# First mixture of experts by row tiles of the chosen experts, shared expert by 16 tiles, and a score pass in the mixture's tail

### What is the reference?

```python
def _L1_ffn_ref(x, gate_w, gate_b, w1, b1, w3, b3, w2, b2, sw1, sb1, sw3, sb3, sw2, sb2):
    D, H, E, K = 128, 176, 8, 2
    def _expert(x, w1, b1, w3, b3, w2, b2):
        h = jax.nn.silu((x @ w1 + b1) * (x @ w3 + b3))
        return h @ w2 + b2
    xf = x.reshape(-1, D)
    scores = jax.nn.softmax(xf @ gate_w.T, axis=-1)
    _, idx = lax.top_k(scores + gate_b, K)
    w = jnp.take_along_axis(scores, idx, axis=-1)
    rw = jnp.zeros((T, E)).at[jnp.arange(T)[:, None], idx].add(w)
    h = jax.nn.silu((jnp.einsum('td,edh->teh', xf, w1) + b1) * (jnp.einsum('td,edh->teh', xf, w3) + b3))
    oe = jnp.einsum('teh,ehd->ted', h, w2) + b2
    y = jnp.einsum('te,ted->td', rw, oe)
    z = _expert(xf, sw1, sb1, sw3, sb3, sw2, sb2)
    return (y + z).reshape(shape)

...
x = _layernorm(x + _L1_attn_ref(...))
x = _layernorm(x + _L1_ffn_ref(...))
x = _layernorm(x + _L2_attn_ref(...))
x = _layernorm(x + _L2_ffn_ref(...))   # grouped-query attention, then 8 experts of width 256, two per token
```

### Which lines change?

The first mixture runs through the code of the second one (`routed_pe`, `routed_act`, `routed_dve`, `routed_pool`, `routed_sp` with p = L1_MOE). Its tiles come in the order 23 routed, 8 shared, 23 routed, 8 shared; shared tiles read XT as it stands and leave their sum with X in ZX. The hidden biases are added by a second product with three bfloat16 rows; VectorE copies one half of the hidden values out of the bank and multiplies, ScalarE takes the silu. The gates of three blocks, their ranks, slots and scatters lie in the attention of layer 1. All 11 score passes of the first unit of the next attention lie in the first mixture's tail (before: beside the chunks of its last block), three of them in the second mixture's. The add of epsilon moves from GpSimd to VectorE's copy of the variance.

```diff
+ROUTED = (L1_MOE, L2_MOE)
...
+SUM_TILE, STATS_TILE = {L1_MOE: {36: 0, 48: 1}, L2_MOE: {31: 0, 43: 1}}, {L1_MOE: {37: 0, 49: 1}, L2_MOE: {32: 0, 44: 1}}
+NORM_TILE, XT_TILE = {L1_MOE: {40: 0, 55: 1}, L2_MOE: {35: 0}}, {L1_MOE: {41: 0, 56: 1}, L2_MOE: {36: 0}}
+PE_PREP_TILE = {L1_MOE: {42: 0, 43: 1, 44: 2, 45: 3, 46: 4}, L2_MOE: {37: 0, 38: 1, 39: 2}}
+ACT_PREP_TILE = {L1_MOE: {44: ["q0"], 46: ["q1", "v"], 47: ["k0"], 49: ["k1"]}, L2_MOE: {37: ["q"], 38: ["k"], 40: ["q1"], 42: ["k1"]}}
+FIRST_S_TILE = {L1_MOE: {53: [0], 54: [1], 55: [2], 56: [3], 57: [4], 58: [5, 6], 59: [7], 60: [8, 9], 61: [10]}, L2_MOE: {44: [0], 45: [1, 2]}}
+GATHER_FIRST = {L1_MOE: (4, 8), L2_MOE: (2, 5)}
+LEFT_S = {1: [], 3: list(range(3, 11))}
...
+HIDDEN = {L1_MOE: 176, L2_MOE: 256}
+SLAB = {p: 2 * n + 2 * P for p, n in HIDDEN.items()}
...
+def quads_of(p):
+    routed = [[(p, g, i, min(4, SLOT_TILES - i)) for i in range(0, SLOT_TILES, 4)] for g in range(GROUPS)]
+    shared = [(p, None, b, NT) for b in range(NB)]
+    if p == L1_MOE:
+        return routed[0] + shared[0:2] + routed[1] + shared[2:4]
+    return routed[0] + routed[1]
...
             def rstd(idx):
 
                 wait(var_ready, idx + 1)
-                g.tensor_scalar(VE[:, :], MS2[:, :], eps, 1.0, ALU.add, ALU.mult)
-                pool.drain()
-                g.tensor_tensor(RSTD[:, :], VE[:, :], neg_half[:, :], ALU.pow).then_inc(rstd_ready, 1)
+                g.tensor_tensor(RSTD[:, :], MS2[:, :], neg_half[:, :], ALU.pow).then_inc(rstd_ready, 1)
...
+                        else:
+                            act.wait_ge(half_ready, n + 1)
+                            at_least(act, ht_ready, k - 1)
+                            a.activation(HH[k % 2 * 2 + j][:, 0:h], GATED_HALF[n % 3], ACT.Silu).then_inc(hh_ready, 1)
...
+                        else:
+                            dve.wait_ge(up_ready, n + 1)
+                            at_least(dve, hh_ready, n - 2)
+                            v.tensor_copy(GATED_HALF[3 + n % 2], up_to[:, 0:h])
+                            dve.drain()
+                            v.tensor_tensor(GATED_HALF[n % 3], up_to[:, h:2 * h], GATED_HALF[3 + n % 2], ALU.mult).then_inc(half_ready, 1)
...
+                    if p == L1_MOE:
+                        at_least(pe, half_ready, n - 2)
+                        mm(to[:, 0:2 * h], rows, w, start=True, stop=False)
+                        mm(to[:, 0:2 * h], ones_bf[0:PARTS, :], bias, start=False, stop=True).then_inc(up_ready, 1)
+                    else:
+                        at_least(pe, hh_ready, n - 2)
+                        mm(to[:, 0:2 * h], rows, w, start=True, stop=True).then_inc(up_ready, 1)
...
             attention_pe(0)
-            moe_pe(L1_MOE)
+            routed_pe(L1_MOE)
             attention_pe(1)
             attention_pe(2)
             routed_pe(L2_MOE)
```

More of the change, by code:

```diff
@@ L223, in tiles_through @@
[L223 to L235, removed]
+GROUP_QUADS = -(-SLOT_TILES // 4)
+HIDDEN = {L1_MOE: 176, L2_MOE: 256}
+HID2 = max(HIDDEN.values())
+SLAB = {p: 2 * n + 2 * P for p, n in HIDDEN.items()}
+W2_ROWS = {L1_MOE: (P, HIDDEN[L1_MOE] + 1 - P), L2_MOE: (P, P)}
+BIAS_COLS = 25
+def quads_of(p):
[4 more added lines that the diff above has]
+    return routed[0] + routed[1]
@@ new lines, with is_routed, group_no @@
+QUAD = [q for p in ROUTED for q in quads_of(p)]
+ROUTED_NO = [sum(x[1] is not None for x in QUAD[:q]) for q in range(len(QUAD) + 1)]
+PAIR_TILES = [min(2, QUAD[k // 2][3] - k % 2 * 2) for k in range(2 * len(QUAD))]
+FIRST_TILE = [sum(PAIR_TILES[:k]) for k in range(len(PAIR_TILES) + 1)]
+PAIRS_OF = {p: [k for k in range(len(PAIR_TILES)) if QUAD[k // 2][0] == p] for p in ROUTED}
+TILE_BASE = {p: FIRST_TILE[PAIRS_OF[p][0]] for p in ROUTED}
+def is_routed(q):
+    return QUAD[q][1] is not None
+def group_no(q):
+    return ROUTED.index(QUAD[q][0]) * GROUPS + QUAD[q][1]
@@ new lines, in part_no, with flushed, run_at, tile_of @@
+def part_no(p, b):
+    return ROUTED.index(p) * NB + b
+def flushed(k):
+    p = QUAD[k // 2][0]
+    return k == PAIRS_OF[p][-1] or p == L2_MOE and k % 2 == 1 and QUAD[k // 2 + 1][1] != QUAD[k // 2][1]
+def run_at(k):
+    n = 0
+    while k > PAIRS_OF[QUAD[k // 2][0]][0] and not flushed(k - 1):
+        k, n = k - 1, n + 1
+    return n
+def tile_of(n):
+    k = max(k for k in range(len(PAIR_TILES)) if FIRST_TILE[k] <= n)
+    return k // 2, k % 2 * 2 + n - FIRST_TILE[k]
+def rows_landed(rq):
+    counts = [x[3] for x in QUAD if x[1] is not None]
+    return 16 * sum(counts[j] for j in range(rq % 2, rq + 1, 2))
@@ L450, in build @@
         FMV = sb("FMV", [P, NT, 2])
-        FMS, FVE, FRSTD = (sb(n, [P, NT]) for n in ("FMS", "FVE", "FRSTD"))
+        FMS, FRSTD = (sb(n, [P, NT]) for n in ("FMS", "FRSTD"))
         qa = sb("qa", [P, 2, 8])
@@ L570, in prep_bank, with gate_tiles, gate_bank @@
             return bank[6]
[L572 to L584, removed]
+        def gate_tiles(b):
+            return slice(b * NT, (b + 1) * NT)
+        def gate_bank(b):
+            return bank[7 if is_last(b) else 6]
         def starts_chain(L):
@@ L685, in load_shift, with routed_sp @@
                                  MSB[g % 2][i * GH:(i + 1) * GH, :]).then_inc(shift_landed[g % 2], 16)
+            def routed_sp(p):
+                for q, (layer, group, at, n) in enumerate(QUAD):
+                    if layer != p or not is_routed(q):
+                        continue
+                    rq = ROUTED_NO[q]
+                    if at == 0:
+                        sp.wait_ge(tiles_ready, group_no(q) + 1)
+                        sp.wait_ge(scattered[group], 16 * 2 * GROUP_TILES * (ROUTED.index(p) + 1))
+                    at_least(sp, xs_t, rq - 1)
+                    for j in range(n):
+                        row = sp.value_load(row_at[0:1, group, at + j:at + j + 1], min_val=0, max_val=(E * GROUP_TILES - 1) * P)
+                        sp.dma_start(XSB[rq % 2][:, j, :], slots_x[group][bass.ds(row, P), :]).then_inc(xs_landed[rq % 2], 16)
             def attention_sp(L):
@@ L715, in _ @@
             attention_sp(0)
+            sp.wait_ge(hidden_split, 1)
+            for i in range(PARTS):
+                sp.dma_start(bias_parts[i:i + 1, :].rearrange("o (a b) -> o a b", b=BIAS_COLS), bias_split3[:, i, :]).then_inc(ld_m1, 16)
+            routed_sp(L1_MOE)
             attention_sp(1)
@@ L913, in unit @@
                         shift(*ahead)
-                    if L == 2:
-                        for part, first, end in SCATTER_BESIDE.get((b, gg), ()):
-                            scatter(L2_MOE, part, range(first, end))
-                    if L == 3 and is_first(b) and gg == 1:
+                    if L in ROUTE:
+                        for part, first, end in ROUTE[L]["scatter"].get((b, gg), ()):
+                            scatter(FEEDS[L], part, range(first, end))
+                    if p - 1 in ROUTED and is_first(b) and gg == 1:
                         gather(p - 1, 3)
-                    if L == 3 and is_first(b) and gg == 3:
+                    if p - 1 in ROUTED and is_first(b) and gg == 3:
                         post_save(p - 1, 3)
@@ L946, in scatter @@
+            def scatter(p, b, some=range(2 * NT)):
+                group = b // GROUP_BLOCKS
+                before = LAYERS[BEFORE[p]]["phase"]
+                rows = XG if p == L2_MOE else tiles(X[:, :], NB * NT)
+                pool.wait_ge(slots_ready, part_no(p, b) + 1)
                 pool.wait_ge(zeroed, 16 * GROUPS)
+                if p == L1_MOE:
+                    pool.wait_ge(x_saved, post_index(before, b) + 1)
                 for n in some:
-                    at, k = group * GROUP_TILES + first + n // 2, n % 2
+                    at, k = b * NT + n // 2, n % 2
@@ new lines, in slots_out @@
+                    a.activation(YSB[rq % 2][:, 0:n, :], tiles(bank[4][:, :])[:, 0:n, :], ACT.Copy).then_inc(ys_ready, 1)
+                    act.wait_ge(ys_ready, rq + 1)
+                    act.dma_start(slots_y[group][at * P:(at + n) * P, :].rearrange("(t p) c -> p t c", p=P),
+                                  YSB[rq % 2][:, 0:n, :]).then_inc(ys_stored[rq % 2], 16)
+                for k in PAIRS_OF[p]:
+                    if run_at(k) == 0:
+                        slots_t(k // 2)
+                    for j in range(PAIR_TILES[k]):
+                        n = FIRST_TILE[k] + j
+                        r = n - TILE_BASE[p]
+                        if p == L2_MOE:
+                            act.wait_ge(up_ready, n + 1)
+                            at_least(act, hh_ready, n - 2)
+                            a.activation(AS[n % 3][:, 0:h], bank[UP_BANKS[n % 3]][:, 0:h], ACT.Silu).then_inc(half_ready, 1)
+                        else:
+                            act.wait_ge(half_ready, n + 1)
+                            at_least(act, ht_ready, k - 1)
+                            a.activation(HH[k % 2 * 2 + j][:, 0:h], GATED_HALF[n % 3], ACT.Silu).then_inc(hh_ready, 1)
```

(150 more changed lines are left out.)

835 lines of the change are left out of this document (280 added, 555 removed).

### What did one profiled run look like?

One profiled execution on the slowest core, in us unless ns is written; L12 is line 12 of the kernel. 1 busy time (PEld: TensorE's weight loads), 2 busy tenths in 40 slices (PEclk: granted clock), 3 DMA queues, 4 the chain that ended last, 5 costly groups with the idle time before them and its releaser, 6 DMA issues.

```text
span 1340.4 us, 23695 instructions
## 1 busy us (share of the span) xinstructions
PE 1125.3 (84%) x7662; PEld 587.4 (44%) x7750; DVE 872.6 (65%) x2409; ACT 699.6 (52%) x1289; POOL 338.0 (25%) x635
## 2 busy tenths in 40 slices
PE   3346899999898999889999999987878677999886
PEld 1222223323355566445545555553544433555445
DVE  5877778687455546767687787773323366678746
ACT  2221676777653344456566666655444344666643
POOL 3332211210020020213313332325022444222112
PEclk7575999999999999999999999998888888999999
DMA  9623323311000030133332412211122421221001
GB/s 284 251 83 99 107 55 103 111 37 37 2 0 1 1 110 16 45 105 104 93 104 69 174 39 78 66 47 50 37 77 68 117 72 51 68 78 48 3 1 32
DMA packets 83810, 98.01 MB, mean 73 GB/s; under 512 B 7435, under 2 KB 71796, under 8 KB 83450
## 3 DMA queue, kind: packets, MB, share of 16 engines
q1 hardware_dynamic: 75562, 89.30, 21.1%
q0 software_dynamic: 2048, 4.20, 1.0%
q10 hardware_dynamic: 6080, 3.02, 0.8%
HBM read 50.38 MB, written 45.22 MB: 71 GB/s over the span
## 4 chain that ended last, share of the span: by engine, by line
PE 53%; issue 16%; DVE 11%; POOL 5%; ACT 5%; DMA 3%; DVEq 2%; another core or an unknown queue 1%; POOLq 1%; SPq 1%; ACTq 0%
PE bank L2047 10%; PE bank L2032 10%; PE bank L2016 9%; PE bank L1997 3%; PE bank L2324 3%; PE bank L2325 3%; PE bank L2337 3%; DVE masked_scores L1494 3%; PE bank L2034 3%; DMA KS<-scr_k 2%; DVE M L1497 2%; PE bank L2238 2%; PE bank L1929 1%; DVE N L1325 1%
## 5 line engine op out<-in xcount | busy, mean ns | idle before, releaser
L1146 ACT ACTIVATE PT<-bank 128x512 f32<-128x512 f32 (+1 forms) x784 | 426.2, 568 | 291.9 <-PE bank L2034 205.5
L2016 PE MATMUL bank<-KS,QS 125*128 125x512 bf16 (+3 forms) x1024 | 311.2, 333 | 38.9 <-DVE M L1494 11.5
L1497 DVE TENSOR_REDUCE M<-bank 128x1 f32<-128x512 f32 (+2 forms) x400 | 257.7, 685 | 94.6 <-PE bank L2016 50.4
L2032 PE MATMUL bank<-QS,KS 128*128 128x256 bf16 (+1 forms) x953 | 279.8, 322 | 20.7 <-ACT PT L1146 14.2
L1494 DVE CUSTOM_DVE_ANT_0 masked_scores<-bank,maskw 128x384 bf16<-128x384 f32 (+1 forms) x384 | 229.2, 622 | 94.2 <-PE bank L2016 80.3
L2047 PE MATMUL bank<-PT,VA 128*32 128x512 f32 (+3 forms) x2048 | 214.5, 491 | 6.8 <-ACT PT L1146 3.3
L2032 PEld LDWEIGHTS bank<-QS,KS 128*128 128x128 bf16 x1024 | 100.2, 99 | 238.5 <-ACT PT L1146 155.5
L2034 PE MATMUL bank<-identb,maskw 128*128 128x128 bf16 x768 | 150.0, 222 | 17.2 <-DMA QS<-MSB 9.4
L2016 PEld LDWEIGHTS bank<-KS,QS 125*128 125x128 bf16 x1024 | 101.6, 100 | 111.7 <-DVE M L1497 27.3
L867 POOL CAST MS<-M 128x16 bf16<-128x16 f32 x64 | 12.7, 198 | 320.9 <-DVE M L1497 320.9
L2034 PEld LDWEIGHTS bank<-identb,maskw 128*128 128x128 bf16 x768 | 76.2, 99 | 21.8 <-issue 8.0
(11 more groups left out here) (285 smaller groups left out, 1671.0 us busy)
## 6 DMA issues: line engine op xcount, KB each, us to landing
scr_q<-PQ SPq DMA_DIRECT2D x48, 384.0 KB, 3.2
QS<-scr_q SPq DMA_DIRECT2D x64, 288.0 KB
scr_k<-PK SPq DMA_DIRECT2D x24, 384.0 KB, 3.3
KS<-scr_k SPq DMA_DIRECT2D x32, 288.0 KB
slots_x<-S SPq DMA_DIRECT2D x2, 4096.0 KB, 30.0
QS<-MSB SPq DMA_DIRECT2D x192, 4.0 KB
MW<-in_m_w SPq DMA_DIRECT2D x1, 3072.0 KB, 13.9
S<-slots_x SPq DMA_DIRECT2D x46, 64.0 KB
```

The lines of the kernel that those rows point to most:

```text
L1146: a.activation(PT[kt % 2][:, js[0]:js[-1] + 1, q0:T], tiles(bank[st_bank(L, g, i)][:, 0:w * len(js)], len(js)), ACT.Exp, scale=c["scale"]) ...
L1497: v.tensor_reduce(M[g % 2][:, t * GH + js[0]:t * GH + js[-1] + 1], tiles(src[:, 0:kl * len(js)], len(js)), AX_X, ALU.max, negate=True).the ...
L2016: r = mm(s, QS[0:ROWS_SHIFT, g * GH + j, t * P:(t + 1) * P], KS[0:ROWS_SHIFT, kv_slot(L, g, j), 0:kl], start=True, stop=not by_pe)
L2032: r = mm(s, KS[:, kv_slot(L, g, j), kt * P:(kt + 1) * P], QS[:, g * GH + j, T - w:T], start=True, stop=not causal)
```

### How long did it take before?

| what | value |
| --- | --- |
| median of 3 runs | 1341.96 us (1337.59 to 1344.83) |
| profiled execution, its own time | 1342.45 us |
| span of the profile | 1340.4 us |
| granted clock, mean | 0.933 |
| PE busy | 1125.3 us (84%) |
| DVE busy | 872.6 us (65%) |
| ACT busy | 699.6 us (52%) |
| POOL busy | 338.0 us (25%) |

### Faster or slower?

The kernel now needs 4.2% more time.

The kernel after takes 1398.45 us, median of 10 runs (1389.07 to 1409.93), beside 1340.43 us before (1337.07 to 1345.85, 10 runs): ratio 1.0424, 95% interval 1.0392 to 1.0456. It is slower. The profiled execution took 1399.28 us, its span is 1397.5 us, the mean granted clock 0.897 (before 0.933).

What follows compares the result with a forecast made beforehand. TensorE was taken to set the pace in the first mixture. 1342 - 20 (mixture) + 4 (handover) - 8 (second tail, normalizations) = 1318 us, lowered to 1314 us for narrower products; range 1286 to 1337 us.

Steps and rivals of the forecast that it cites:

- TensorE sets the pace in the first mixture: First mixture, kernel before: TensorE busy 42.71 of 45 us at full clock, while VectorE and ScalarE have slack.
- the price of a tile: First mixture: 46 routed tiles at 2.35 us, 108 us, and 16 shared at 2.0 us, 32 us, from the second mixture.
- 6 us for extra work: First mixture: about 6 us for preparation and score passes that now wait inside the tail.
- the 20 us that were forecast: First mixture: routed and shared tiles take 146 us against 166 us for the dense chunks, 20 us less.
- The levels of both mixtures: First mixture's whole time: 166 us with dense chunks before, 146 us with routed and shared tiles after.
- the narrower products pull this down a little: First mixture's tiles: products of 352 columns, not 512, lower the forecast from 1318 to 1314 us.
- The 16 down products: First mixture before: each of 52 dense chunks issues two 512-column products and 16 down products; a chunk costs 3.2 us.
- the longer chain (copy, product, silu) and late stacks: First mixture: chain and late score-pass stacks stall TensorE, 2.8 us a tile, 174 us; kernel about 1352 us; slower 0.07.
- routing work during the first attention is off TensorE's path: Attention ahead of the first mixture: the routing work moved there adds nothing to the time.
- The handover to the next attention: Behind the first mixture: hands over as the second does, gathers on GpSimd, first unit's score passes done; 4 us charged.
- The 8 us to be given back: Second mixture's tail and every normalization: earlier score passes and the dropped GpSimd step give back about 8 us, an estimate.

### Why was the prediction wrong?

The forecast was 1314 us (1286 to 1337) from 1342; the kernel took 1398 us, 4.2% more than before. The main cause: the new tile changes, within every pair of tiles, between products of 128 rows and products of 49 rows. With the 49-row products (and the transposes that feed them) padded with zeros to 128 rows, and nothing else changed, the kernel took 1358.0 us, 40 us less. The changes cost and not the short product: with the same products merely reordered, so that half of the changes fall away, it took 1373.5 us. The second cause, about 22 us, is the routing work in the attention ahead of the mixture, which the forecast had put at nothing.

- That TensorE sets the pace in the first mixture was right, before and after: it was busy 166.0 of 176.0 us before and 188.7 of 205.0 us after. But the mean granted clock of the mixture fell from 0.99 to 0.76.
- The step that failed most is the price of a tile. It was carried over from the second mixture (2.35 us routed, 2.0 us shared, 140 us for 62 tiles, with 6 us for extra work 146 us); measured were 205.0 us, 3.31 us a tile. The second mixture's products all have 128 rows, so its rows could not hold this cost. The new hidden width, 176 and a bias row, leaves a second chunk of 49 rows: the down products of a pair of tiles took 1.57 us at full clock where the second mixture's took 0.89 us. Over 31 pairs that is 21 us at full clock. Padding returned 40 us of the mixture's time (205.0 to 164.9 us); the other 19 us fit the granted clock, whose mean over the mixture was 0.89 with the padding; this split is worked out, not measured by itself, and why the clock is lower with mixed rows was not tried.
- With the 3-row bias product padded as well, so that all rows of a tile were alike, the mixture took 157.5 us. That is 18.5 us less than the dense one's 176.0 us, near the 20 us that were forecast, and 2.54 us a tile, where the second mixture before took 2.50 us by the same measure (114.9 us for 46 tiles). So the price itself would have held for equal rows. The levels of both mixtures were put about 10 us too low (146 and 166 us), which cancels in the difference by luck.
- The last 4 us of the forecast, "the narrower products pull this down a little", had no working, and the trace has it the other way: the up product of 352 columns and its bias product take 1.04 us together at full clock, the 512-column up product of the second mixture 0.86 us. The 16 down products that it counts in a dense chunk are 4 products, 8 records in the trace; no term of its sum rests on them.
- The forecast named the longer chain (copy, product, silu) and late stacks as the strongest way to the other side, at 2.8 us a tile. The direction was right, the cause not: with the copy left out of the chain the kernel took 1404.5 us, no better. The late stacks were not tried by themselves. With all rows padded TensorE's idle time ahead of the routed up products was 25.2 us; the largest named part of it, 10.9 us, is the wait for ScalarE to evacuate the gathered rows' transposes. Whether the longer chain has a part in that was not tried.
- The second step that failed: "routing work during the first attention is off TensorE's path". It cost 22.4 us up to the mixture's first product. With the routing of three blocks taken out, the attention's last exponential started at 362 us and not at 386 us; with the scatters alone taken out, the attention up to 348 us stayed nearly as slow (70 exponentials from 276 us on against 66; 84 before). TensorE had been busy 69.0 of 72 us in that stretch before, but the score products go through VectorE's row maxima one behind the other, and VectorE's short steps (4 us in a row for the table of tiles) and the rank products that wait for them stand in that line. TensorE's listed waits grew from 4.5 to 20.7 us.
- The handover to the next attention was right in direction: 4 us were charged; from the mixture's last down product to the second mixture's first up product 10.9 us were lost, and 4.0 us with the 49-row products padded. So part of the loss came with the mixed rows; what of the rest belongs to the handover and what to the attentions was not tried.
- The 8 us to be given back in the second mixture's tail and by the shorter normalization: from the second mixture's first product to the end 5.2 us came back, and only 2.6 us in the profile with the 49-row products padded.

In sum: -20 forecast and +29.0 measured for the mixture, 0 and +22.4 for the attention before it, +4 and +10.9 behind it, -8 and -5.2 for the rest. With all rows padded the kernel took 1353.3 us, still more than before: its mixture was 18.5 us shorter, but began 25.4 us later.

### What carries over to other kernels?

A product's price holds for its own number of rows and for its neighbours': before carrying a tile's time to another width, see whether products of fewer rows stand between full ones, and pad them with zeros or put like beside like; here more multiplications made the kernel 3% faster. An engine's mean busy share does not say that small steps are free beside it: where two engines hand a bank back and forth, a step in the queue of the less busy one can hold up the other (here 22 us in one attention). The time freed by a smaller stage also has to cover the preparation that moves into the stages around it, and here it did not, even with all rows padded.

### What did the hardware show that was not expected?

- Half the clock in a stretch where the profile shows TensorE without a gap. In the kernel after the granted clock fell to 0.50 (1.2 GHz) near 442 us and was back at 1.00 near 489 us; from 460 to 480 us TensorE was busy 20.00 of 20 us. Ahead of the fall it had run at full clock from 435 us on, with one wait of 1.04 us that ended at 440.2 us. The clock came back while the same mix of rows still ran. With the short products padded TensorE was busy less, 56.02 of the 70 us from 430 to 500 us, and the clock was 0.85 in place of 0.60. Over the whole mixture the mean clock was 0.76 with four changes of rows a pair, 0.84 with two, and 0.89 with the 49-row products padded. How the changes of rows and the clock hang together was not tried further.
- A change between 128 and 49 rows costs 0.14 to 0.20 us at full clock, more than one of the instructions that it separates (with padding, the 8 down products of a pair take 0.89 us, 0.11 us each).
- A 3-row product behind the up product costs too, but less: padded to 128 rows, the up product ahead of it takes 0.60 us in place of 0.69 us behind full down products.
